# Four-layer hybrid network: constants of the two attention layers loaded and prepared during the layer ahead of each, split parts cleared by VectorE

**Trace summary.** The page is one execution under the profiler, slowest core; times in us unless marked ns, Lnnn a source line. Parts: engine busy times, 40 slices in busy tenths (PEclk is TensorE's granted clock), DMA queues, the critical chain, the costliest instruction groups (busy, mean ns, idle before and its releaser), DMA issues.

```text
span 6214.5 us, 145806 instructions
## 1 busy us (share of the span) xinstructions
PE 5346.4 (86%) x43064; PEld 2191.6 (35%) x43064; DVE 4957.7 (80%) x9330; ACT 4801.7 (77%) x8146; POOL 3128.8 (50%) x3692
## 2 busy tenths in 40 slices
PE   6649999999999998457999989998999899989997
PEld 5324444444444444442222222222222222222222
DVE  7837766767677675738999989999999899989995
ACT  1239989989899998215888888888888888888887
POOL 0037777777777776612444444444444344444443
PEclk9879999999999999677999999999999999999999
DMA  3010000000000000230000000000000000000000
GB/s 113 21 45 10 10 10 8 10 11 10 10 9 10 10 10 7 66 105 7 9 9 9 9 10 9 9 9 10 9 9 9 10 9 9 9 10 9 9 8 5
DMA packets 400111, 104.64 MB, mean 17 GB/s; under 512 B 348547, under 2 KB 398676, under 8 KB 398804
## 3 DMA queue, kind: packets, MB, share of 16 engines
q1 hardware_dynamic: 398163, 94.72, 7.1%
q10 hardware_dynamic: 1152, 0.05, 0.0%
HBM read 61.17 MB, written 33.56 MB: 15 GB/s over the span
## 4 chain that ended last, share of the span: by engine, by line
PE 24%; DVE 16%; issue 8%; ACT 3%; POOL 3%; DVEq 1%; DMA 0%; SPq 0%; ACTq 0%; POOLq 0%
DVE d_peaks L2296 12%; PE d_p_o L2124 7%; PE d_p_s L2111 5%; PE d_p_k L2140 5%; ACT d_wt L2007 2%; PE d_p_s L2213 2%; POOL d_rstd L1919 2%; PE d_p_s L2097 1%; PE d_p_s L2171 1%; PE d_p_s L2162 1%; DVE d_total L2306 1%; POOL d_xl L1923 1%; ACT d_answers L2003 1%; DVE d_rank L2388 1%; DVEq L2291 1%
## 5 line engine op out<-in xcount | busy, mean ns | idle before, releaser
L2296 DVE TENSOR_REDUCE d_peaks<-d_p_k 128x1 f32<-128x512 f32 x4096 | 2610.3, 683 | 242.8 <-PE d_p_k L2140 221.1
L2007 ACT ACTIVATE d_wt<-d_p_s 128x512 f32<-128x512 f32 x4096 | 2199.9, 616 | 416.0 <-PE d_p_s L2111 415.4
L771 ACT ACTIVATE b_wt<-b_sq 128x1024 f32<-128x1024 f32 (+3 forms) x1536 | 1240.0, 845 | 8.0 <-issue 8.0
L2124 PE MATMUL d_p_o<-d_wt,d_v_pad 128*32 128x512 f32 x8192 | 1095.5, 607 | 2.6 <-ACT d_o_sb L2012 1.9
L2140 PE MATMUL d_p_k<-d_kT,d_qT 64*128 64x512 bf16 x4096 | 800.8, 385 | 209.1 <-DVE d_peaks L2296 189.1
L680 POOL TENSOR_TENSOR b_sq<-b_sq 128x1024 f32<-128x1024 f32 (+1 forms) x512 | 849.6, 1680 | 234.4 <-DVE b_sq L995 234.4
L760 ACT ACTIVATE b_sq<-b_p_s 128x1024 f32<-128x1024 f32 (+2 forms) x1024 | 775.5, 757 | 180.2 <-PE b_p_s L831 173.3
L2111 PE MATMUL d_p_s<-d_qT,d_kT 64*128 64x512 bf16 x4096 | 801.4, 387 | 60.7 <-ACT d_wt L2007 40.4
L995 DVE TENSOR_TENSOR b_sq<-b_p_s,b_tri 128x1024 f32<-128x1024 f32 (+1 forms) x512 | 551.0, 1088 | 271.2 <-PE b_p_s L831 205.7
L1962 POOL TENSOR_TENSOR d_answers<-d_answers,d_mix 128x2048 f32<-128x2048 f32 x64 | 233.0, 3641 | 955.2 <-DVE d_mix L2397 955.2
L844 PE MATMUL b_p_o<-b_wt,b_v_pad 128*32 128x512 f32 (+2 forms) x6144 | 669.7, 508 | 1.9 <-ACT b_wt L771 1.0
(11 more groups left out here) (293 smaller groups left out, 7508.7 us busy)
## 6 DMA issues: line engine op xcount, KB each, us to landing
c_slots<-t SPq DMA_DIRECT2D x128, 128.0 KB, 2.5
a_xt<-in_x SPq DMA_DIRECT2D x4, 2048.0 KB, 14.7
a_w<-in_L_conv_W SPq DMA_DIRECT2D x64, 128.0 KB, 2.8
t<-a_rows SPq DMA_DIRECT2D x32, 256.0 KB, 2.4
b_x_in<-t SPq DMA_DIRECT2D x64, 128.0 KB, 2.7
t<-b_result SPq DMA_DIRECT2D x64, 128.0 KB, 2.2
t<-c_slots SPq DMA_DIRECT2D x64, 128.0 KB, 1.9
d_x_in<-t SPq DMA_DIRECT2D x64, 128.0 KB, 2.7
```

What stands on the lines that cost most here:

```text
L771: act.activation(wt[:, n % RING, :, 0:m], sq[:, n % SQ_RING, :, 0:m], ACT.Silu, scale=1.0 / D).then_inc(weighed, 1)
L2007: act.activation(wt[:, n % RING, :], tile(n)[:, :], ACT.Exp, scale=SCALE).then_inc(s_used, 1)
L2124: ins = pe.matmul(p_o[32 * h:32 * h + 32, :], v_pad[:, slot, kb, h, :], wt[:, (H * a + h) % RING, :], start=(kb == 0), stop=(kb == J - 1), ...
L2296: dve.tensor_reduce(peaks[:, m, r:r + 1], bank((m, r))[:, :], X, ALU.max).then_inc(k_used, 1)
```

**Starting point.**

| | us |
|---|---|
| median of 3 runs (lowest, highest) | 6225.48 (6224.43, 6227.87) |
| the profiled execution, its own time | 6216.34 |
| its span, first to last instruction | 6214.5 |
| PE busy | 5346.4 (86%) |
| DVE busy | 4957.7 (80%) |
| ACT busy | 4801.7 (77%) |
| POOL busy | 3128.8 (50%) |

**Reference program.**

```
x = x + conv0(gn(x))          # per position 32->32 matrix, gelu, 32->32 matrix, own weights for each of 1024 positions
x = x + conv1(gn(x))          # expand, running mean over the rows, sigmoid gate, contract
t = tokens(x)                 # (64, 1024, 32)
t = t + silu_attention(ln(t)) # 4 heads of 8; causal squared scores through silu; a Toeplitz position term; layernorm, gate, relu
t = t + expert_choice(ln(t))  # 16 experts choose 8 tokens of each image
t = t + softmax_attention(ln(t))
t = t + router(ln(t))         # top 2 of 8 experts per token
```

**Change tried.** Two classes are added, `SiluConstants` and `RouterConstants`. Each holds the constant tensors of one attention layer and has methods for their parts: `clear` (POOL memsets and masks), `load` (the SP transfers), `load_positions` (silu only: the way of `last_row` through DRAM to `hankel`) and `make` (POOL: `last_row`, `rel` and the split of the biases, which was DVE's work). The tensors are allocated ahead of the two layers that use them, and the layer ahead calls the methods: the positionwise layers those of the silu layer, and expert choice those of the softmax layer. The memset of `parts` moves from POOL to DVE. `v_pad` stays with POOL.

```diff
 def positionwise_layers(nc, t, after):
     # sync, behind the loop over the conv0 weights
+            after.load(sp, t)
+            after.load_positions(sp, t)
     # gpsimd
+            after.clear(pool)
             for n in range(2):
                 pool.wait_ge(var_made, n + 1)
                 pool.tensor_tensor(rstd[:, :], var[:, :], minus_half[:, :], ALU.pow).then_inc(rstd_made, 1)
+            after.make(pool)
...
+    def make(self, pool):
+        pool.wait_ge(self.const_in, self.N_CONST)
+        pool.tensor_copy(self.last_row[:, :], ...).then_inc(self.rel_made, 1)
+        pool.tensor_copy(self.rel[:, 0:self.LATER], ...).then_inc(self.rel_made, 1)
+        pool.wait_ge(self.rel_made, 2)
+        split_bias(pool, self)
+        pool.wait_ge(self.hankel_in, 16)
+        pool.tensor_copy(self.rel[:, self.LATER:], self.hankel[:, ::-1]).then_inc(self.rel_made, 1)
...
+def split_bias(pool, kept):
+    pool.tensor_copy(kept.bias_hi[:, :], kept.bias_in[:, :]).then_inc(kept.bias_step, 1)
+    pool.wait_ge(kept.bias_step, 1)
+    pool.tensor_tensor(kept.bias_left[:, :], kept.bias_in[:, :], kept.bias_hi[:, :], ALU.subtract).then_inc(kept.bias_step, 1)
...
+    for k, part in enumerate((kept.bias_hi, kept.bias_mid, kept.bias_lo)):
+        pool.tensor_copy(kept.bias[32 * k:32 * k + 1, :], part[32 * k:32 * k + 1, :]).then_inc(kept.bias_made, 1)
+        pool.wait_ge(kept.bias_made, k + 1)
 def silu_attention_layer(nc, t, kept):
     # gpsimd
             pool.memset(v_pad[:, :, :, :, :], 0.0).then_inc(cleared, 1)
-            pool.memset(parts[:, :, :, :, :, :], 0.0).then_inc(ident_made, 1)
     # vector, in place of the split of the biases
+            dve.memset(parts[:, :, :, :, :, :], 0.0).then_inc(parts_cleared, 1)
+            dve.wait_ge(parts_cleared, 1)
+            dve.wait_ge(kept.masks_made, 3)
+            dve.wait_ge(kept.const_in, N_CONST)
 def expert_choice_layer(nc, t, after):
     # sync
             for k in range(2, ROUNDS):
                 load(k)
+            after.load(sp, t)
     # gpsimd
+            after.clear(pool)
             for k in range(ROUNDS):
...
+            after.make(pool)
 def softmax_attention_and_router_layer(nc, t, kept):
     # gpsimd
-            pool.memset(parts[:, :, :, :, :, :, :], 0.0).then_inc(cleared, 1)
     # vector, in place of the split of the biases
+            dve.memset(parts[:, :, :, :, :, :, :], 0.0).then_inc(cleared, 1)
+            dve.wait_ge(ones_made, 6)
```

More of the change, by code:

```diff
@@ L26, in mid, with positionwise_layers @@
     return ap.rearrange("p (j o) -> p j o", o=1).broadcast_to([ap.shape[0], ap.shape[1], n])
-def positionwise_layers(nc, t):
+def positionwise_layers(nc, t, after):
     with ExitStack() as ctx:
@@ L496, in silu_attention_layer @@
         SQ_RING, RING, LAG = 8, 8, 5
[L497 to L519, removed]
+        LATER, BIAS, N_CONST = kept.LATER, kept.BIAS, kept.N_CONST
+        ident, ident16, tri, ones, minus_half = kept.ident, kept.ident16, kept.tri, kept.ones, kept.minus_half
+        w_in, w_u, w_out, bias = kept.w_in, kept.w_u, kept.w_out, kept.bias
+        gamma, beta, rel = kept.gamma, kept.beta, kept.rel
         x_in = sb("x_in", [P, 2, J, C])
@@ L655, in _ @@
         def _(pool):
[L656 to L663, removed]
-            pool.memset(v_pad[:, :, :, :, :], 0.0).then_inc(cleared, 1)
-            pool.memset(parts[:, :, :, :, :, :], 0.0).then_inc(ident_made, 1)
[L666 to L671, removed]
+            pool.memset(v_pad[:, :, :, :, :], 0.0).then_inc(cleared, 1)
+            pool.wait_ge(cleared, 1)
+            pool.wait_ge(kept.cleared, 9)
             def body(st):
@@ L1166, with expert_choice_layer @@
 HID = 128
-def expert_choice_layer(nc, t):
+def expert_choice_layer(nc, t, after):
     with ExitStack() as ctx:
@@ L2268, in _ @@
         def _(dve):
-            dve.memset(bias[:, :], 0.0).then_inc(peak_step, 1)
-            dve.wait_ge(const_in, N_CONST)
-            done = [1]
-            def ready(ins):
-                done[0] += 1
-                ins.then_inc(peak_step, 1)
-                dve.wait_ge(peak_step, done[0])
-            ready(dve.tensor_copy(bias_hi[:, :], bias_in[:, :]))
-            ready(dve.tensor_tensor(bias_left[:, :], bias_in[:, :], bias_hi[:, :], ALU.subtract))
-            ready(dve.tensor_copy(bias_mid[:, :], bias_left[:, :]))
-            ready(dve.tensor_tensor(bias_left[:, :], bias_left[:, :], bias_mid[:, :], ALU.subtract))
-            ready(dve.tensor_copy(bias_lo[:, :], bias_left[:, :]))
-            for k, part in enumerate((bias_hi, bias_mid, bias_lo)):
-                dve.tensor_copy(bias[32 * k:32 * k + 1, :], part[32 * k:32 * k + 1, :]).then_inc(bias_made, 1)
-            dve.wait_ge(ident_made, 8)
+            dve.memset(parts[:, :, :, :, :, :, :], 0.0).then_inc(cleared, 1)
+            dve.wait_ge(ones_made, 6)
             def body(win):
@@ L2499 @@
     t["t4"] = nc.dram_tensor("out", (B * S, C), F32, kind="ExternalOutput").ap()
-    positionwise_layers(nc, t)
-    silu_attention_layer(nc, t)
-    expert_choice_layer(nc, t)
-    softmax_attention_and_router_layer(nc, t)
+    with ExitStack() as ctx:
+        kept = SiluConstants(nc, ctx)
+        positionwise_layers(nc, t, kept)
+        silu_attention_layer(nc, t, kept)
+    with ExitStack() as ctx:
+        kept = RouterConstants(nc, ctx)
+        expert_choice_layer(nc, t, kept)
+        softmax_attention_and_router_layer(nc, t, kept)
     r = run(nc, [{"in_" + k: a for k, a in arrays.items()}], core_ids=[0])
```

276 lines of the change are left out of this document (178 added, 98 removed).

**Forecast.** It took the two layer prologues as idle time coming off one for one. Terms -42.1, -47.4, +9.0 and +2.5 sum to -78.0 us: 6138.3 from the profiled 6216.34, forecast as a median of 6147.5, range 6133 to 6162.

**Outcome.**

| | before | after |
|---|---|---|
| median, us | 6225.05 (6224.43 to 6227.87, 4 runs) | 6144.41 (6141.91 to 6145.17, 4 runs) |
| the profiled execution, us | 6216.34 | 6144.6 |

The account below looks back on a forecast made before the run.

Parts of the forecast that it names:

- Silu prologue: Start of silu attention: first sum at 335.7 in place of 377.81 us, set by the image load, -42.1 us.
- Softmax prologue: Start of softmax attention: first sum at 2752.4 in place of 2799.77 us, DVE's memset on the path, -47.4 us.
- rival C: Both attention starts: first stages start later than placed, something hidden being late; 5 to 10 us, 6152 to 6158; chance 0.13.
- POOL's work in the positionwise layers: Pass 2: POOL's `make`, 11.1 us, takes turns with DVE's operations on SBUF; +9.0 us, ends 0 and 13.5.
- The same in expert choice: Behind the last scaling: POOL's `make` delays two DVE operations that read SBUF alone; +2.5 us, ends 0 and 6.
- Nothing for clearing, loads and clock: POOL's clearing and SP's loads hide in waits of the layers ahead, PE's clock stays low at both starts: no cost.
- Rival A: POOL's copies let DVE through, so its work is free and the whole 89.5 us comes: 6136.0; chance 0.2.
- rival B: Positionwise layers and expert choice: taking turns costs more, 24.5 to 29.5 us lost, 6160.5 to 6165.5; chance 0.12.
- rival E: Constants arrive later than the layer needs them, prologue keeps part of its wait; half the gain gives 6186; chance 0.02.
- Rival D: POOL's casts or single-partition operations run so slowly that `make` outlasts its layer; 6449 at 30 ns an element; chance 0.01.

Follow-up runs that it names:

- late_both_timed: late_both run once more, on the same chip as the changed kernel: 6135.69 us, ratio 0.9854.
- late_and_shared: late_both, with softmax `v_pad` cleared by POOL in expert choice, and DVE clearing two of three `parts`, POOL the third: 6133.8 us, ratio 0.9849.
- late_first: Changed kernel with POOL's `make` in the positionwise layers, all but `last_row`, held back until DVE's last residual: 6139.8 us, ratio 0.9862.
- split_twice: Changed kernel with POOL's eight-operation split of the silu biases done a second time: pass-2 stretch 132.3 us against 128.1 and 128.7.
- memsets_added: Changed kernel with eight POOL memsets of 1280 elements added behind the silu bias split: pass-2 stretch 128.1 us, as in the changed kernel.
- late_both: late_first, with POOL's `make` in expert choice also held back until the pooling of all rounds is done: 6139.34 us, ratio 0.9862.

**Why the prediction was right.**

- **Silu prologue, -42.1:** -42.2. The memset took 1.76 us (1.7 expected) and the first sum came 2.8 us behind the barrier.
- **Softmax prologue, -47.4:** -46.1. Of the missing 1.3 us some 0.2 is the memset (5.18 us, 5.0 expected) and the rest its start, 1.35 us behind the barrier, where I took the old 0.2; that is a small piece of rival C. In late_both_timed it was 1.35 us again, and 0.92 with the smaller memset of late_and_shared; the trace names no cause, and it stays open.
- **POOL's work in the positionwise layers, +9.0:** 6.7 to 7.4 by the pass-2 stretch. The mechanism is the one named: it vanishes with late_first, grows with split_twice and doesn't with memsets_added. The size was off by some 2 us. The price of POOL's work accounts for 0.6 of it: a copy or cast costs about 1.1 ns an element where I took 1.2, so 10.5 us in place of 11.1. The rest is that I let DVE bear every turn, where POOL bears a part: its casts took 1.16 us in pass 2 and 0.82 alone, and from 200.91 to 214.72 it took 13.8 us for its 10.5 us of work. What I took off for cover was too much: only one operation with an input in PSUM (L265 at 212.49, 0.74 us) lay beside that work, not three.
- **The same in expert choice, +2.5:** 3.1 to 3.2, and that it comes so near is luck. The two held operations lost 1.2 us, half of what I put down for them; the other 1.9 us came through PE's clock, which I had at nothing (see late_both).
- **Nothing for clearing, loads and clock:** for the clearing and the loads that holds. The second power started at 190.28 us before and 189.88 after, and the first variance of expert choice came 19.5 and 19.6 us behind its barrier. For the clock it holds at the two starts and not in expert choice, as just said. At the start of the silu layer the window behind the first sum reads 0.59 before and after, with nearly the same work: 380 to 400 us before, 345 to 365 after.

```profile
380.00:400.00 20.00, 7.87 (x42) 5.06 (x42) 7.66 (x18) 0.98 (x2) 7.36 (x10) 0.59 0.04 7
```
```profile
345.00:365.00 20.00, 8.07 (x42) 5.19 (x42) 7.66 (x18) 0.98 (x2) 7.38 (x10) 0.59 0.04 7
```

The sum of the terms, -78.0, is exact by luck: +7.1 lies 1.9 us on one side of its forecast, -46.1 and +3.2 lie 1.3 and 0.7 us on the other. The median of before less that of after is 80.6 us, and 88.9 on the second chip; the silu layer alone varied by 13 us between profiles, so whole runs don't confirm the sum to the microsecond. Rival A (POOL's work is free) falls by the pass-2 stretch, rival B by the size of both delays, rival C by the first sums at 2.8 and 7.3 us, rival E by POOL's rows, where neither split waits for a load (200.91 behind the power, 2626.30 behind the last scaling). Rival D needed POOL's `make` to outlast the layer, while it is done at 214.7, 125 us ahead of the barrier.

**What to carry to other kernels.**

Where a layer's constants are loaded behind a barrier, the whole chain of clearing, loading and preparing is idle time, and it hides in the layer ahead almost entirely. What it costs there depends less on how long the idle engine works than on what DVE does meanwhile: in these runs POOL's copies, casts and subtractions took turns with DVE's operations on SBUF, so they belong beside stretches in which DVE reads PSUM or waits; POOL's memsets cost it nothing. A held DVE operation can cost more than its own delay, when PE waits for it and comes back at the lower clock. And a memset that was hidden comes onto the path when its cover goes, so it is to be costed again: here where it ran was worth 9.7 us.

**What the runs showed of the hardware beyond that.**

- A power on POOL held nothing up: DVE's operation with two SBUF inputs took its 2.29 us in the middle of one of 10.57 us. Beside POOL's copies, casts and subtractions such an operation ends only behind the end of POOL's. The Trainium skill, page "SBUF — State Buffer", section "Who interferes with whom", makes the exclusion hold for any GpSimd instruction that reads SBUF; the turns in pass 2 agree with it, and so do the eight memsets, which only write and hold nothing up; the power's row does not.
- A DVE copy of one SBUF input (L255, 0.43 us alone, 0.93 beside POOL) and an operation of one tensor with scalars (L1596, 1.07 beside POOL; 0.75 in the earlier trace rows) are held up as well. The same section lists copies and tensor_scalar operations among those that can.
- On POOL a copy to one partition takes as long as a cast on 96: 0.82 us both for 768 elements. A subtraction takes twice that, 1.64 us.
- Clearing `parts` of the softmax layer takes DVE 5.18 us as 6144 four-byte elements and POOL 10.35 us as 12288 two-byte ones, 0.84 ns an element on either. POOL's memset of `v_pad`, 3072 four-byte elements, took 2.66 us, 0.87 ns each. So by these rates the number of elements makes the difference, and the engine hardly any. That DVE can do it beside POOL's `v_pad` is the other part of the gain. A four-byte memset of `parts` on POOL wasn't run.
